# The opening of a two-layer transformer kernel: order of its loads, eviction patterns of its convolution, place of its small work

## The diff under test

x stays third on SyncE's queue. Before the weight pieces the queue waits until all filter rows have landed, and then first issues the rotation weights (`ropew`), which now have a semaphore of their own. ScalarE's queue waits for `col` before it issues the loads of the filter rows. The rotation tables and two small copies on VectorE come before the evictions instead of behind them. The evictions of the convolution go through their elements with the channel index innermost, not the tile. For tile 0 the copy of the second projection comes ahead of the squares of the first, and its last turn of q and k comes ahead of the turn of the next tile. TensorE does 12 and 6 transposes of the identity around `turn_y(0)`. GpSimd clears `bd` after the last rest of h2, not in tile 0.

```diff
         def conv_out(q, b, tiles):
...
-            src = ps[SEQ * q:SEQ * (q + 1), 4:8, :].rearrange("p e (i t b) -> p e i t b", i=SEQ // 2, b=BT)
-            dst = hid[rows].rearrange("p t (e s i c) -> p s c e i t", e=4, s=PAIR, c=2)
-            return dst[:, s, c, :, :, tiles], src[:, :, :, tiles, b]
+            src = ps[SEQ * q:SEQ * (q + 1), 4:8, :].rearrange("p e (i t b) -> p e t i b", i=SEQ // 2, b=BT)
+            dst = hid[rows].rearrange("p t (e s i c) -> p s c e t i", e=4, s=PAIR, c=2)
+            return dst[:, s, c, :, tiles], src[:, :, tiles, :, b]
...
             sp.dma_start(xT[:], x_T).then_inc(ld_x, 16)
+            sp.wait_ge(ld_shifts, 16 * (BT + 1))
+            sp.dma_start(ropew, rope_w).then_inc(ld_rope, 16)
             for i in range(NPROJ):
                 sp.dma_start(raw0(i), w_qkv0[ORDER[i]]).then_inc(ld_piece[i] if i < RAWS else ld_late[i - RAWS], 16)
             sp.wait_ge(s_conv_mm, 1)
-            sp.dma_start(ropew, rope_w).then_inc(ld_small, 16)
...
-                if t == 0:
-                    pool.wait_ge(s_ada_mm, 1)
-                    G.memset(bd[:], 0.0).then_inc(s_bd_zero, 1)
-
...
             h2_lo(EARLY)
+            pool.wait_ge(s_ada_mm, 1)
+            G.memset(bd[:], 0.0).then_inc(s_bd_zero, 1)
...
+            act.wait_ge(ld_cols, 16)
             for g in range(BT - 1):
                 act.dma_start(shifts[SEQ * g:SEQ * (g + 1), :], flat_w(g, run)).then_inc(ld_shifts, 16)
...
-                A(raw[:, k, :], src, ACT.Copy).then_inc(s_raw_ready, 1)
+                if t >= 1 or k != 1:
+                    A(raw[:, k, :], src, ACT.Copy).then_inc(s_raw_ready, 1)
+                if k == 0 and t == 0:
+                    act.wait_ge(s_proj0, 2)
+                    A(raw[:, 1, :], ps[:, 1, :], ACT.Copy).then_inc(s_raw_ready, 1)
...
-                    if k == 3 and t + 1 < TILES:
+                    if k == (3 if t >= 1 else 4) and t + 1 < TILES:
                         take_y(t + 1)
...
-            dve.wait_ge(s_conv_mm, 1)
-            take_conv(Y_FIRST)
-            y_lo(0)
-            take_conv(Y_REST)
-            dve.wait_ge(ld_small, 48)
+            dve.wait_ge(ld_rope, 16)
             for i in range(4):
                 V.tensor_tensor(tables[:, i, :], k_("cos" if i % 2 == 0 else "sin"), ropew[:, i, :],
                                 ALU.mult).then_inc(s_tables_ready, 1)
...
+            dve.wait_ge(s_conv_mm, 1)
+            take_conv(Y_FIRST)
+            y_lo(0)
+            take_conv(Y_REST)
...
+            keep_warm(12, 0)
             turn_y(0)
+            keep_warm(6, 0)
...
-                        turn_qk(0, range(QK - 1))
+                        turn_qk(0, range(QK))
                         turn_y(1)
-                        turn_qk(0, (QK - 1,))
```

More of the change, by code:

```diff
@@ L215, in build_program @@
         ld_small = sem("ld_small")
+        ld_rope = sem("ld_rope")
         ld_xtok = sem("ld_xtok")
@@ L1689, in _ @@
                 if s == TILES:
-                    pe.wait_ge(ld_small, 48)
+                    pe.wait_ge(ld_small, 32)
                     for t in range(3):
```

## The computation

```python
def _L0_cond_ref(x, w, b):                 # w = cond_2048[:, None, :], 32 taps
    K, D = w.shape[0], x.shape[-1]
    y = jax.lax.conv_general_dilated(x, w, window_strides=(1,), padding=[(K - 1, 0)],
                                     feature_group_count=D, dimension_numbers=('NWC', 'WIO', 'NWC'))
    return y + b

# _L0_ffn_ref(y, ...), the part behind it
h = rmsnorm(hidden, attn_norm_w)
q = (h @ q_w.T).reshape(B, S, Hq, hd)       # 16 heads of 128; k and v: 4 heads
k = (h @ k_w.T).reshape(B, S, Hkv, hd)
v = (h @ v_w.T).reshape(B, S, Hkv, hd)
q, k = rmsnorm(q, q_norm_w), rmsnorm(k, k_norm_w)
q, k = apply_rope(q, cos, sin), apply_rope(k, cos, sin)
attn = softmax(causal(q @ k.T * scale)) @ v
hidden = hidden + attn @ o_w.T              # then a mixture of 8 experts
...
x = x + _L0_ffn_ref(_L0_cond_ref(x, ...), ...)
x = x + _L1_ffn_ref(_L1_cond_ref(x, cond_2048, ...), ...)
```

## Where the time went without the edit

| | before |
|---|---|
| time, median of 3 (lowest to highest) | 633.84 us (633.71 to 634.53) |
| the profiled execution's own time | 631.51 us |
| its span in the profile | 629.4 us |
| mean granted TensorE clock | 0.98 |
| TensorE matmul busy | 594.1 us, 94% |
| VectorE, ScalarE, GpSimd busy | 377.3, 344.0, 210.6 us |

### One profiled run, no edit

The page is one execution under the profiler, slowest core; times in us unless marked ns, Lnnn a source line. Parts: engine busy times, 40 slices in busy tenths (PEclk is TensorE's granted clock), DMA queues, the critical chain, the costliest instruction groups (busy, mean ns, idle before and its releaser), DMA issues.

```text
span 629.4 us, 13410 instructions
## 1 busy us (share of the span) xinstructions
PE 594.1 (94%) x5474; PEld 499.7 (79%) x5474; DVE 377.3 (60%) x668; ACT 344.0 (55%) x864; POOL 210.6 (33%) x222
## 2 busy tenths in 40 slices
PE   3679999999999999999998999999999999999997
PEld 1568888888888788888887888888788887788875
DVE  2589787778877667786755252352615276683553
ACT  2495688668876554553446454455445455555430
POOL 0566342544344603453334040122313026432000
PEclk9588999999999999999999999999999999999999
DMA  8551000000000039445100130102120001210023
GB/s 274 199 218 60 2 2 3 3 2 1 3 2 2 28 111 290 126 139 176 40 0 22 49 101 2 33 10 93 35 68 1 2 0 36 69 33 1 0 70 133
DMA packets 13676, 38.35 MB, mean 61 GB/s; under 512 B 2320, under 2 KB 3856, under 8 KB 13008
## 3 DMA queue, kind: packets, MB, share of 16 engines
q1 hardware_dynamic: 13376, 36.46, 17.8%
q10 hardware_dynamic: 240, 1.05, 0.6%
HBM read 36.39 MB, written 1.11 MB: 60 GB/s over the span
## 4 chain that ended last, share of the span: by engine, by line
PE 80%; DVE 9%; ACT 6%; DMA 2%; issue 2%; POOL 1%; SPq 0%; DVEq 0%; ACTq 0%
PE ps L1532 19%; PE ps L1533 18%; PE ps L1534 18%; PE ps L1650 8%; PE ps L1839 4%; PE ps L1609 2%; PE ps L2025 2%; DMA xT<-in_x_T 2%; ACT hid L697 2%; PE ps L1639 1%; PE ps L1827 1%; PE ps L1627 1%; DVE strm_lo L1364 1%; ACT strm_hi L927 1%; PE ps L1561 1%
## 5 line engine op out<-in xcount | busy, mean ns | idle before, releaser
L517 POOL TENSOR_TENSOR w_lo<-raw_w,w_hi 128x1024 fp32r<-128x1024 f32 x24 | 58.6, 2458 | 161.9 <-ACT w_hi L666 139.6
L1364 DVE SCALAR_TENSOR_TENSOR strm_lo<-ps,col,strm_hi 128x512 fp32r<-128x512 f32 x32 | 24.0, 750 | 104.3 <-ACT strm_hi L927 103.4
L1532 PE MATMUL ps<-w_hi,act_hi 128*128 128x512 f32 x160 | 66.3, 414 | 4.9 <-ACT junk L659 3.3
L912 ACT ACTIVATE work<-ps,col 128x512 f32<-128x512 f32 x64 | 43.9, 689 | 44.6 <-PE ps L1534 44.6
L1532 PE MATMUL ps<-act_hi,w_hi 128*128 128x512 f32 x160 | 63.5, 397 | 3.1 <-ACT work L912 2.3
L1533 PE MATMUL ps<-w_lo,act_hi 128*128 128x512 f32 x160 | 63.9, 399 | 0.0
L1534 PE MATMUL ps<-w_hi,act_lo 128*128 128x512 f32 x160 | 63.7, 398 | 0.0
L1534 PE MATMUL ps<-act_hi,w_lo 128*128 128x512 f32 x160 | 62.4, 390 | 0.0
L1533 PE MATMUL ps<-act_lo,w_hi 128*128 128x512 f32 x160 | 62.4, 390 | 0.0
L1650 PE MATMUL ps<-raw_w,xT 128*128 128x256 f32 x256 | 61.3, 380 | 0.0
L1650 PEld LDWEIGHTS ps<-raw_w,xT 128*128 128x128 f32 x256 | 46.3, 190 | 5.3
(11 more groups left out here) (201 smaller groups left out, 1435.3 us busy)
## 6 DMA issues: line engine op xcount, KB each, us to landing
raw_w<-in_w_attn SPq DMA_DIRECT2D x20, 512.0 KB, 3.7
raw_s<-in_w_moe SPq DMA_DIRECT2D x11, 384.0 KB, 5.9
work<-comb_dram SPq DMA_DIRECT2D x21, 128.0 KB, 2.9
raw_w<-in_w_qkv SPq DMA_DIRECT2D x4, 512.0 KB, 12.3
raw_w<-in_w_o SPq DMA_DIRECT2D x1, 2048.0 KB, 7.7
work<-comb_dram SPq DMA_DIRECT2D x8, 256.0 KB, 4.9
raw_s<-in_w_ffn SPq DMA_DIRECT2D x8, 256.0 KB, 2.8
bd<-in_w_ada SPq DMA_DIRECT2D x1, 1536.0 KB, 6.5
```

The source lines that it names most:

```text
L517: G.tensor_tensor(flat(w_lo[:, slot]), raw, flat(f32(w_hi[:, slot])), ALU.subtract).then_inc(s_piece_lo, 1)
L912: A(dst[:, h * BANK:(h + 1) * BANK], src, ACT.Identity, bias=c_(b, 4 * j + h)).then_inc(s_q1_copied, 1)
L1364: V.scalar_tensor_tensor(flat(strm_lo[:, n % SS]), ps[:, 4 + n % 2, :], c_("bv", 4 * UNITS[u][0] + h), flat(f32(strm_hi[:, n % SS])), ALU. ...
L1532: mm(dst, ah, bh, start=start and i == 0, stop=False, **flags)
```

## A guess before measuring

The prediction took the first 57 us to be bound by waits, not TensorE's work, with ScalarE the chain after the convolution. Gains of 3.2 + 1.5 + 1.0 + 1.5 = 7.2 turn 633.8 into 626.6 us, range 623.5 to 630.0.

## Measured

The edit saved 0.68% of the run time.

| | before | after |
|---|---|---|
| time, median (lowest to highest) | 633.40 us (631.17 to 634.94) | 629.17 us (624.97 to 633.37) |
| ratio of after to before, 95% interval | | 0.9932, [0.9912, 0.9951] |
| the profiled execution's own time, its span | 631.51, 629.4 us | 626.71, 624.6 us |
| mean granted TensorE clock of that execution | 0.98 | 0.992 |
| first projection of tile 1 starts, in the trace | 56.66 us | 49.77 us |

The change made the kernel faster by 4.2 us between the medians, 0.7%. Between the two traces the opening gained more, 6.9 us, and the whole span 4.8.

What follows compares the result with a forecast made beforehand.

Steps and rivals of the forecast that it cites:

- The term for the evictions: ScalarE's sixteen copies after the convolution: channels innermost saves 1.5 us of a possible 3.5, as PSUM reads stride further.
- The feared slower kernel: Convolution evictions: PSUM reads at half rate add 0.45 to 0.9 us each, pieces hold ScalarE 3 us; 638 us, slower 0.05.
- The term for the loads: Opening: with weight pieces held back, x and filter land earlier and the convolution starts near 12.7, not 15.9; 3.2 us.
- the wrong limit: Convolution start: bias matmuls ending at 12.0 us were taken to hold it, giving a start near 12.7.
- The held-back pieces: Weight pieces issued after the filter: they land from about 14.5 us, before ScalarE is free, so they cost nothing.
- The copy ahead of the squares: Tile 0: copying the second projection before the first one's squares spares about 1.0 us of 1.03 on the chain.
- The step on the memset: Ada addition in the opening: moving the memset of bd to GpSimd's idle time gains 1.5 us of 3.0.
- TensorE passes the gain on: Stages after the opening: they run back to back on TensorE, so the opening's gain, 7.2 us in sum, is kept.

## Looking back

### Why the direction was right and the sum too large

The forecast was 626.6 us, 7.2 less than before, added up from 3.2 for the loads, 1.5 for the evictions, 1.0 for a copy moved ahead and 1.5 for a moved memset. Measured were 629.17 us, 4.2 less.

**The main cause is the evictions.** With the channels-innermost evictions alone the kernel before went from 633.68 to 629.61 us, ratio 0.994 with interval [0.992, 0.996]; that is as much as the whole change gave (633.40 to 629.17). In the trace of the kernel before ScalarE is the chain behind the convolution, with sixteen copies in program order ahead of the projection's. A copy of 384 elements fell from 845 to 498 ns in the changed kernel (510 with the evictions alone), one of 128 from 396 to 275: 1.75 ns an element became 0.87 ((845 - 396)/256 and (498 - 275)/256). VectorE's copies fell from 859 to 559 and from 393 to 292. The number of inner runs is not what made the old slope: in the old order both sizes go through 64 of them, of 2 or 6 elements, and still differ by 449 ns. The new order writes SBUF in steps of 8 bytes instead of 1,024, and reads PSUM in steps of 128 bytes instead of 16. The Trainium skill says of this (SBUF — State Buffer, "Door 1: The DMA port swizzle") that SBUF has 16-byte lines and that at least two hits in a line are needed for full bandwidth. The halved slope agrees with the write side as the limit; no run here changed one side alone, so that the write side is the limit is argued and not shown.

**The term for the evictions was too small.** The prediction took 1.5 us of a possible 3.5, since the PSUM side would stride further. ScalarE's second set fell by 2.78 us and its first by 0.97; of the first set only 0.2 reached TensorE in the changed kernel's trace, because VectorE's share of the set then ended last (0.8 in the trace with the evictions alone). About 3.0 us of the opening's gain are this. The feared slower kernel, in which the longer steps in PSUM halve the rate of these copies, fell: each copy became 0.10 to 0.35 us shorter. Its 638 us was also the low end of its own terms: sixteen copies longer by 0.45 us each and 3 us of waiting, with the other gains of 5.7, make 638.3, and with 0.9 us for some of them it is more.

**The term for the loads was too large.** It forecast 3.2 us from an earlier start of the convolution, with the filter landed near 11 us. The convolution started 2.3 us earlier (13.60 for 15.91): the filter's loads wait for `col` until 2.6 us and the last of them lands at 12.2, 1.2 later than I took. The prediction also had the wrong limit: it let the convolution wait for the bias matmuls, which ended at 12.0 in the kernel before. They now ended at 8.9, as their constants landed at 3.8 for 6.8 us, and the convolution waited for the filter and for VectorE's first product on it. The loads alone, in the kernel before, gave 2.3 us, 631.36 us, ratio 0.9965 with interval [0.9944, 0.9985]. The held-back pieces cost ScalarE nothing, as forecast, though the first landed at 16.3 us and not at 14.5: it had split three of them and then still stood idle for 0.35 us until the convolution was done.

**The copy ahead of the squares was counted on a path that no longer binds.** It put the first rotation 1.03 us closer to the end of the evictions, as forecast; VectorE then waited 0.61 us for the next copy. But TensorE's fifth projection goes into the PSUM bank of the first and waits for the first one's squares, and these now come behind one more copy of 0.49 us. From the end of ScalarE's evictions to the fifth projection it took 1.80 us in the kernel before and 2.29 in the changed one, and in the changed kernel's trace the chain runs through this projection and not through the rotations. In the kernel before:

```profile
40.58 0.63 PE L1532 MATMUL ps<-w_hi,act_hi 128*128 128x512 f32 x1 [3.31 <-ACT junk L659]
```

The evictions end at 38.78 there, and at 33.36 in the changed kernel, whose fifth projection starts at 35.65. So in that trace the chain shows nothing of the 1.0 us, and TensorE's fifth projection came 0.5 us later. No run took this part alone.

**The step on the memset failed.** The prediction said that its new place is idle time of GpSimd and counted 1.5 us for moving it. GpSimd was idle there, but VectorE was not: a cast of 0.17 us in the routing of the last tile took 1.40, to the very end of the memset (221.81), and TensorE waited 1.31 us for VectorE at the head of the expert stage, where it had stood still for 0.11 (from 230.16 to 230.27). So the memset's wait was moved and in part removed: between the traces the move gained 2.4 us in the opening and lost 1.2 at the expert stage. Between medians nothing is left: with the memset put back in tile 0 the changed kernel took 629.28 us, the same as with it moved (629.17). The Trainium skill (SBUF — State Buffer, "Who interferes with whom") states that copy, cast and tensor_scalar on VectorE can take a port pair that GpSimd shares, and that the second to issue is blocked until the first is done; the traces agree in three places: this cast, the ada addition of 3.15 to 3.38 us under the memset, and the casts of the identity and the mask.

**Those two casts were missed.** With the tables formed during the convolution, VectorE makes them while GpSimd subtracts weight pieces, and each waits out one subtraction of 2.33 us (three take 7.00): 2.27 and 2.37 us for 0.23 and 0.17 before. VectorE's evictions began at 22.30, 0.5 us behind ScalarE's. In the three further traces with the loads and the tables as changed (old evictions, no transposes, memset put back) only the first cast took 2.3 us, the second 0.17, and VectorE's evictions began with the end of the convolution; so this cost is at most 0.5 us and not in every execution. What a place ahead of GpSimd's work would give was not tried.

**"TensorE passes the gain on" held only in part.** Tile 1 began 6.9 us earlier, but from the scores of tile 1 to those of tile 7, the last, this lead shrank from 6.76 to 5.83 us. The changed kernel needs 1.17 to 1.33 us for the 32 small matmuls with the probabilities in all tiles but the last, the kernel before 1.11 in all of them. The growth is there in each of the four traces of a kernel with the 18 transposes of the identity and in none of the four without. It isn't the clock, which was 1.0 in this stretch of both. Why 18 more instructions at 22 us should do this later is left open. Without them the changed kernel took 627.37 us, ratio 0.9904 with interval [0.9880, 0.9929], against 0.9932 with [0.9912, 0.9951]; so they may cost up to the 1.8 us between the medians, and they didn't help. They did lift the clock for tile 0's projections (steps of 0.23 us for 0.43), where ScalarE's copies set the end.

**The account.** The evictions alone gave 4.1 us and the loads alone 2.3, and the whole change 4.2. If the two added up, to 6.4, the other parts together cost about 2 us; no run has just these two. Beside the old evictions the other parts cost more: the kernel before with the loads alone took 631.36 us (0.9965, interval [0.9944, 0.9985]), and with all of the change but the evictions 635.48 (1.0022, [1.0002, 1.0042]). So the order, the tables, the transposes and the memset together were a loss. The transposes are the largest candidate by the medians, up to 1.8 us, the memset is neutral, the blocked casts cost 0.5 us at most, and the second copy ahead of the squares is a candidate with 0.5; its share and the tables' were not isolated. That the forecast came within 2.6 us of the measured time is partly luck: the evictions gave more than their 1.5 us, while the copy and the memset, counted at 2.5 together, and the transposes, counted at nothing, showed no gain between medians or on the chain.

**The clock widened the spread.** From the fifth projection of tile 0 to its scores TensorE now sets the pace: 12.8 us in the changed kernel's trace, 14.5 without the transposes (35.31 to 49.80), 17.0 with the evictions put back. The 48 small ada matmuls within it took 5.28, 7.16 and 6.97 us; the granted clock was 1.0 through them in the first and 0.5 in part of them in the others. Before, VectorE's rotations and the ada addition covered this stretch, so that the clock mattered less. From the opening's 6.9 us to the 4.8 of the whole span the loss is in the traces: 0.9 in the small matmuls of the tiles and 1.2 at the expert stage. From 4.8 to the 4.2 between medians it is luck with the clock, as the changed kernel's profiled execution lay 2.5 us below its median and the other one 1.9 below its own.

### What to carry to other kernels

When a strided eviction is on the chain, look at its slope per element: here it halved, from 1.75 to 0.87 ns, when the step in SBUF went from 1,024 to 8 bytes, although the step in PSUM grew from 16 to 128. Copies of two lengths are enough to see the slope. When an instruction of GpSimd is moved to its idle time, check VectorE at the new place for small casts and scalar operations that feed the chain. Before an instruction is moved ahead for one engine, check which other engine waits for what now comes behind it: the copy for VectorE's rotations held up a PSUM bank for TensorE. A gain read from one trace's opening should be compared with medians, as TensorE's clock can differ by microseconds from one execution to the next once TensorE sets the pace.

### What the runs showed of the hardware

A cast of 128x8 elements on VectorE took 1.40 us beside a GpSimd memset of 3.52 and 0.17 without; VectorE's copies from PSUM to SBUF kept 0.29 us each while GpSimd subtracted. Four products of 128x128 elements on VectorE took 5.36 us beside GpSimd's subtractions in the changed kernel with the weight pieces loaded at once, and 0.89 in the changed kernel.

TensorE pauses in the convolution after the same 158 matmuls in each trace, with nothing that the profile shows to wait for: 1.12 us in the kernel before, 1.74 in the changed one, where weight pieces are in flight. The transfers are not needed for the longer pause: with the pieces loaded at once in the changed kernel it was 1.78 us, and nothing was in flight then (from 20.7 to 22.4 us the DMA share was 0.00). No run told the cause.

The granted clock also fell to its lower level (1.2 of 2.4 GHz) for some 3 us near 600 us in some traces and not in others. Here in the kernel before with the evictions alone, windows of 4 us (the granted clock is the third value from the end):

```profile
594.00:598.00 4.00, 3.69 (x25) 3.04 (x24) 3.86 (x16) 2.23 (x4) 0.00 (x0) 1.00 0.02 4
598.00:602.00 4.00, 4.00 (x12) 2.98 (x11) 0.71 (x4) 0.60 (x1) 0.00 (x0) 0.58 0.00 0
```

It cost that trace about 1.6 us: its lead on the kernel before was 2.96 us at 598.8 and 1.38 at 603.5.
